# VectorE weighs two expert pairs behind the next turn's logit products, and GpSimd's logit products run a turn ahead

## The edit

Pair 2 of chunk k-3 is weighed in turn k between the first logit product and its reduction, pair 3 between the second one and its reduction. GpSimd's product gets a buffer of its own, and for turn k+1 it is made in turn k after the value product, ahead of the second normalisation. GpSimd's wait for the summed values of the turn before now stands ahead of its value product.

```diff
+        plast = sb("plast", [P, CH * KW * D])
...
         def logit_products(eng, k, i):
             u = ap_of(...)
-            return eng.tensor_tensor(products(i), u, window(D, zall, k * CH, i, 0), ALU.mult)
+            out = products(i) if i < ND - 1 else plast[:, :].rearrange("p (t k d) -> p t k d", t=CH, k=KW)
+            return eng.tensor_tensor(out, u, window(D, zall, k * CH, i, 0), ALU.mult)
...
+            def last_products(k):
+                if k > 0:
+                    pool.wait_ge(sm_ready, k)
+                pool.wait_ge(uv_saved, upto(k, 2) * CH)
+                apart(pool, zs_ready, upto(k, 3), True)
+                logit_products(pool, k, ND - 1).then_inc(sp_ready, 1)
+
             def turn(k):                                     # GpSimd
-                if has(k, 0, NCH - 1):
-                    if has(k, 1, NCH):
-                        pool.wait_ge(av_done, k)
-                    pool.wait_ge(uv_saved, upto(k, 2) * CH)
-                    apart(pool, zs_ready, upto(k, 3), True)
-                    logit_products(pool, k, ND - 1).then_inc(sp_ready, 1)
+                if k == 0:
+                    last_products(0)
                 if has(k, 3, NCH + 2):
                     summed(k - 3)
...
                 if has(k, 0, NCH - 1):
                     pool.wait_ge(uv_saved, upto(k, 3) * CH)
                     apart(pool, at_ready, k + 1, True)
+                    if has(k, 1, NCH):
+                        pool.wait_ge(av_done, k)
                     value_products(pool, k, ND - 1).then_inc(apl_ready, 1)
+                if has(k, 0, NCH - 2):
+                    last_products(k + 1)
                 if has(k, 0, NCH - 1):
                     apart(pool, var2, k + 1)
...
                 for i in range(ND):                          # VectorE, scores(k)
                     if i < ND - 1:
-                        after(own.add(logit_products(dve, k, i)))
+                        t = own.add(logit_products(dve, k, i))
+                        if k > 2:
+                            weigh(k - 3, 2 + i)
+                        after(t)
+                        t = own.add(dve.tensor_reduce(lg[:, :, KW * i:KW * i + KW], products(i), AX.X, ALU.add))
                     else:
                         dve.wait_ge(sp_ready, k + 1)
-                    t = own.add(dve.tensor_reduce(lg[:, :, KW * i:KW * i + KW], products(i), AX.X, ALU.add))
-                    if i == 0 and k > 2:
-                        weigh(k - 3, 3)
+                        t = own.add(dve.tensor_reduce(lg[:, :, KW * i:KW * i + KW], plast[...], AX.X, ALU.add))
...
                 if now:                                      # VectorE, turn(k)
                     scores(k)
                 elif k > 2:
+                    weigh(k - 3, 2)
                     weigh(k - 3, 3)
...
                 if now:
                     stats2(k)
-                if ex_:
-                    weigh(k - 2, 2)
```

More of the change, by code:

```diff
@@ L1171, in scores @@
                     if i < ND - 1:
-                        after(own.add(logit_products(dve, k, i)))
+                        t = own.add(logit_products(dve, k, i))
[3 more added lines that the diff above has]
+                        t = own.add(dve.tensor_reduce(lg[:, :, KW * i:KW * i + KW], products(i), AX.X, ALU.add))
                     else:
                         dve.wait_ge(sp_ready, k + 1)
-                    t = own.add(dve.tensor_reduce(lg[:, :, KW * i:KW * i + KW], products(i), AX.X, ALU.add))
-                    if i == 0 and k > 2:
-                        weigh(k - 3, 3)
+                        t = own.add(dve.tensor_reduce(lg[:, :, KW * i:KW * i + KW],
+                                                      plast[:, :].rearrange("p (t k d) -> p t k d", t=CH, k=KW),
+                                                      AX.X, ALU.add))
                 after(t)
```

## What the kernel has to compute

```python
h = concatenate([tokens(x), text(x_txt)], axis=1)          # 64 x 96 x 64
h = h + attention(layernorm(h))
h = h + experts(layernorm(h))

# attention, for dilation i in (1, 2, 3)
logits = einsum('bnc,bnkc->bnk', q, window(k)) * scale      # 3 neighbours
outs.append(einsum('bnk,bnkc->bnc', softmax(logits), window(v)))
# mean over the dilations, then @ Wproj + bproj

# experts
w, top_idx = softmax(top_2(xn @ Wr + br)) ; w_full = spread(w, top_idx)
for e in range(8):
    y = y + (gelu(xn @ W1[e] + b1[e]) @ W2[e] + b2[e]) * w_full[..., e, None]
```

## The kernel as it stood

| what | value |
|---|---|
| time, median of 3 (lowest to highest) | 490.99 us (489.65 to 493.02) |
| the profiled execution's own time | 490.77 us |
| its span | 488.9 us |
| busy: TensorE, VectorE, GpSimd, ScalarE | 362.9, 275.3, 222.3, 194.4 us |
| chain that ended last, shares | PE 41%, DVE 34%, POOL 8%, issue 7%, ACT 7% |
| of these, logit products on VectorE (L356) | 7% of the span |
| L356 on VectorE | 24 times, mean 1553 ns, busy 37.3 us |
| L1260 on VectorE | 48 times, mean 684 ns, 29.0 us idle before them, released by L944 |

### Its profile

One profiled execution on the slowest core, in us unless ns is written; L12 is line 12 of the kernel. 1 busy time (PEld: TensorE's weight loads), 2 busy tenths in 40 slices (PEclk: granted clock), 3 DMA queues, 4 the chain that ended last, 5 costly groups with the idle time before them and its releaser, 6 DMA issues.

```text
span 488.9 us, 7173 instructions
## 1 busy us (share of the span) xinstructions
PE 362.9 (74%) x2484; PEld 229.7 (47%) x2484; DVE 275.3 (56%) x860; ACT 194.4 (40%) x406; POOL 222.3 (45%) x254
## 2 busy tenths in 40 slices
PE   2999978887673365488787878787887877868872
PEld 2988457787663124254343525252535342424320
DVE  1114134557644145867586777777786879695321
ACT  0200312233231442348464555556464625252651
POOL 6701001543463343634556474738383828181432
PEclk9999999688965556679999999999999999898997
DMA  6700223422000000000000000000000000000000
GB/s 241 221 1 1 80 96 154 162 84 82 3 1 0 1 0 0 1 0 1 1 11 1 13 0 13 1 11 1 11 1 12 0 12 1 11 0 12 12 5 16
DMA packets 7943, 15.60 MB, mean 32 GB/s; under 512 B 4004, under 2 KB 6052, under 8 KB 7396
## 3 DMA queue, kind: packets, MB, share of 16 engines
q1 hardware_dynamic: 5698, 14.59, 8.7%
q10 hardware_dynamic: 1698, 0.43, 0.4%
q0 software_dynamic: 512, 0.13, 0.2%
HBM read 13.51 MB, written 1.64 MB: 31 GB/s over the span
## 4 chain that ended last, share of the span: by engine, by line
PE 41%; DVE 34%; POOL 8%; issue 7%; ACT 7%; DMA 1%; SPq 0%; POOLq 0%; DVEq 0%; ACTq 0%
PE PS L727 37%; DVE img L356 7%; DVE lg L1175 6%; POOL rt L444 5%; DVE img L360 5%; DVE img L1260 3%; PE PS L944 2%; POOL rt L442 2%; ACT reg L634 1%; DVE reg L1096 1%; DVE ss L1113 1%; DMA img<-in_img 1%; ACT img L664 1%; ACT zall L641 1%; DVE at L1192 1%
## 5 line engine op out<-in xcount | busy, mean ns | idle before, releaser
L664 ACT ACTIVATE img<-PS,b 128x512 f32<-128x512 f32 x96 | 60.4, 681 | 24.5 <-PE PS L727 24.4
L727 PE MATMUL PS<-z2T,w1g 64*128 64x512 f32 x192 | 54.5, 640 | 17.7 <-ACT img L664 17.7
L727 PE MATMUL PS<-img,w 128*64 128x512 f32 x192 | 52.2, 622 | 16.2 <-DVE img L1260 16.2
L727 PE MATMUL PS<-img,ident 128*128 128x256 f32 x216 | 57.2, 426 | 6.3 <-DVE img L360 4.5
L475 POOL TENSOR_SCALAR nm<-mm 128x4 f32<-128x4 f32 x24 | 6.6, 273 | 112.8 <-DVE mm L1217 99.1
L727 PEld LDWEIGHTS PS<-img,ident 128*128 128x128 f32 x216 | 45.4, 216 | 22.9 <-issue 14.2
L1260 DVE TENSOR_TENSOR img<-PS,wf 128x512 f32<-128x512 f32 x48 | 32.8, 684 | 29.0 <-PE PS L944 29.0
L672 ACT ACTIVATE img<-PS,b2c 128x512 f32<-128x512 f32 x48 | 32.9, 685 | 30.4 <-PE PS L727 30.4
L442 POOL TENSOR_SCALAR rt<-ss 128x8 f32<-128x8 f32 (+2 forms) x24 | 8.2, 342 | 78.4 <-DVE ss L1113 77.2
L944 PE MATMUL PS<-ident,img 128*128 128x128 f32 x192 | 31.3, 286 | 13.8 <-ACT img L672 13.8
L356 DVE TENSOR_TENSOR img<-reg,zall 128x768 f32<-128x768 f32 x24 | 37.3, 1553 | 6.9 <-ACT zall L641 6.9
(11 more groups left out here) (161 smaller groups left out, 682.3 us busy)
## 6 DMA issues: line engine op xcount, KB each, us to landing
img<-in_img SPq DMA_DIRECT2D x4, 1024.0 KB, 8.8
ids<-idrows SPq DMA_DIRECT2D x4, 960.0 KB, 4.3
zall<-idrows SPq DMA_DIRECT2D x4, 960.0 KB, 5.5
out<-hall SPq DMA_DIRECT2D x24, 64.0 KB, 2.0
w<-in_w SPq DMA_DIRECT2D x3, 256.0 KB
idg<-in_ids,tok POOLq DMA_INDIRECT x16
wqkvT<-in_wqkvT ACTq DMA_DIRECT2D x1, 144.0 KB
wbd<-in_wemb ACTq DMA_DIRECT2D x8, 2.0 KB
```

What stands on the lines that cost most here:

```text
L664: act.activation(hT[:, e % NHT, :, :], PS[:, 2 + e % 2, :].rearrange("p (t n) -> p t n", t=CH), ACT.Gelu, bias=b1[:, e:e + 1]).then_inc(h_ ...
L727: return pe.matmul(out, lhsT, rhs, start=start, stop=stop, skip_group_check=True)
```

## Forecast, written ahead of the run

It took waits between VectorE and TensorE to bound each turn from turn 3 on (23.55 us); nine turn boundaries at 1.45 us give 13.1 us less, so 478 us, range 469 to 487.

## Measured

New time over old: 0.9723, so faster.

The changed kernel takes 477.55 us (median of 4 runs, 474.99 to 479.58) against 491.31 us before (4 runs, 489.65 to 493.02). The ratio is 0.9723, with a 95% interval of 0.9686 to 0.9759: 13.8 us less. The four runs fall into two pairs, 475.0 and 475.7 us at a mean granted TensorE clock of 0.911 and 0.907, and 479.4 and 479.6 us at 0.898, and the one that was profiled is of the slower pair; its span of 477.8 us lies 11.1 us under the span before.

What follows compares the result with a forecast made beforehand.

Steps and rivals of the forecast that it cites:

- the longer leg: From turn 3 on: TensorE's own list with ScalarE's part, about 22.1 us a turn, once pair 0 is weighed 1.45 us earlier.
- VectorE's leg: VectorE's share of the waits between VectorE and TensorE in a turn, claimed to lose all 2.42 us of the first logit product.
- the ring: From turn 3 on, VectorE waits 2.29 us for TensorE's pair 2, TensorE 1.45 us for VectorE's pair 0; a turn lasts 23.55 us.
- spare: About 1 us a turn, to cover what is lost where the second logit product now meets GpSimd's sums.
- the forecast 13.1 us: Gain over nine turn boundaries (chunks 0 to 8) at 1.45 us each; 21.8 us at most if TensorE also shortened.
- The way to the other side: Pairs 2 and 3 inside the scores: VectorE waits, GpSimd delays products and pair 0; 494 us, slower given a 0.06 chance.

## Looking back

### Why the prediction was right

**The main cause, measured.** In a full turn (turns 3 to 8, in which every stage runs) TensorE waited 1.45 us, at the second matmuls of expert pair 2, for VectorE to weigh pair 0, because VectorE came late from the scores. With the change it waits 0.17 us, and the turn is 1.28 us shorter (23.55 to 22.27 us): the wait that went is the turn that went. Six such turns gave 7.9 us of the 11.1 us between the profiled spans. Neither part does it alone. With VectorE's order alone the wait is 0.76 us, the turn 22.87 us and the kernel 485.15 us; with GpSimd's product made a turn ahead alone they are 0.91 us, 23.00 us and 485.07 us; with both the kernel takes 477.55 us.

**The mechanism was right.** It was forecast that the first logit product would move into VectorE's wait for pair 2 and cost about 0.95 us there instead of 2.42; it took 0.93. It was forecast that GpSimd's product would do no harm where it goes, into VectorE's idle time ahead of the attention's addition: in full turns it stretches a small routing instruction to 1.82 us, and 0.99 us of idle time is left behind it. It was forecast that TensorE, with ScalarE's part, would then be the longer leg at about 22.1 us; with pair 0 also weighed ahead of the routing a turn lasted 22.04 us with no VectorE instruction in its chain.

**The mis-sized step: VectorE's leg.** The prediction had VectorE's way through the ring lose all 2.42 us, about 1 us more than the 1.45 us that TensorE waited, and took that as spare for whatever the second product would lose. From the weighing of pair 2 to that of pair 0 it went from 13.58 us (356.50 to 370.08) to 12.31 us (348.71 to 361.02): it lost 1.27 us. These are the rows of before:

```profile
356.50 0.69 DVE L1260 TENSOR_TENSOR img<-PS,wf 128x512 f32<-128x512 f32 x1 [2.29 <-PE PS L944]
...
364.08 0.43 DVE L1182 TENSOR_TENSOR lg<-lg,mx 128x36 f32<-128x36 f32 x1
...
370.08 0.68 DVE L1260 TENSOR_TENSOR img<-PS,wf 128x512 f32<-128x512 f32 x1
```

The second logit product rose from 0.95 to 1.56 us and the softmax's subtraction from 0.43 to 0.77 us, both beside GpSimd's sums. The meetings moved; they didn't end. Two waits are new as well, which the prediction didn't have: 0.25 us for ScalarE's tanh and 0.24 us for TensorE's routing logits. With the third logit reduction left out VectorE only waited longer for the tanh, 1.59 us, so in that run a lighter list didn't bring pair 0 forward. The last 0.17 us of TensorE's wait stayed since pair 0 stood behind the routing in VectorE's list; with pair 0 ahead of it they were gone.

**The count of turns was wrong too.** The prediction took nine turns at 1.45 us, 13.1 us. The wait of 2.29 us ahead of pair 2 stands at seven turn boundaries, not nine, for the late turns have no projection between; and in turn 9, the seventh, TensorE still waited 1.77 us for pair 0, against 1.88 before. The gain was given back there: VectorE waits 1.25 us for the tanh instead of 0.30, GpSimd no longer waits for ScalarE, its run-ahead product follows its value product at once, and VectorE's small subtraction ahead of pair 0 takes 1.07 us instead of 0.17. The turn even grew, from 23.98 to 25.56 us, for TensorE was busy 20.61 us in it instead of 18.93, at a granted clock of 0.93 instead of 1.00. Before and after (window, its length, busy time of TensorE, its weight loads, VectorE, ScalarE and GpSimd, granted clock, DMA share, GB/s):

```profile
376.11:400.09 23.98, 18.93 (x90) 9.73 (x90) 17.91 (x51) 11.79 (x24) 12.12 (x11) 1.00 0.02 5
```
```profile
367.05:392.61 25.56, 20.61 (x90) 10.89 (x90) 17.76 (x51) 11.79 (x24) 11.91 (x11) 0.93 0.02 5
```

**What closed the gap to the forecast 13.1 us.** Turn 1 fell from 19.66 to 17.14 us: VectorE had stood 1.54 us at its third reduction for GpSimd's product, which is now ready.

```profile
201.82 0.95 DVE L1175 TENSOR_REDUCE lg<-img 128x12 f32<-128x768 f32 x1 [1.54 <-POOL img L356]
```

The granted clock was 0.65 there before and 0.70 after, and TensorE was busy 0.9 us less, so about 1.6 of the 2.5 us are that wait. It went with GpSimd's part: the turn is 17.34 us with that alone and 19.86 us with VectorE's order alone. The prediction didn't price this. It wasn't all kept: turn 2 rose from 19.95 to 21.28 us, at a granted clock of 0.92 instead of 1.00. The late turns gave 2.1 us. These rows show the stretch of turns 9 to 11 in the same way, before, after, and with pair 0 ahead of the routing:

```profile
376.11:448.00 71.89, 55.22 (x246) 28.84 (x246) 54.98 (x154) 31.19 (x62) 35.35 (x31) 0.95 0.03 6
```
```profile
367.05:436.82 69.77, 56.27 (x246) 29.41 (x246) 51.46 (x154) 31.18 (x62) 32.90 (x30) 0.93 0.03 6
```
```profile
365.30:426.27 60.97, 51.63 (x246) 26.66 (x246) 50.28 (x153) 30.85 (x62) 32.93 (x30) 1.00 0.03 7
```

A clock of 0.93 or 0.95 says that a part of the stretch ran at the lower of the two levels; the six full turns ahead of it ran at 1.00 before and after, with TensorE busy most of the time. The late turns became 2.1 us shorter although TensorE was busy 1.05 us longer in them at the lower clock, and its waits for pair 0 there fell by 1.1 us in all (1.88, 2.62 and 2.61 us before, 1.77, 2.57 and 1.67 us after). What else shortened them, and how much the edit would give there at one clock, these runs don't settle. So 478 us came out by a per-turn gain 0.17 us too large and a count of turns too high, made up for by turns that weren't priced: the mechanism was right, the close hit was luck. No single run took that time either; two took 475 and two 479.5 us.

**The way to the other side.** It was feared that pairs 2 and 3 inside the scores would make VectorE wait for TensorE. VectorE does wait 1.45 us for pair 2, but TensorE's own leg ends last there, and the wait was 2.29 us before. It was also feared that the products and pair 0 would fall on GpSimd instructions under way, at up to 1.5 us each: the second product did, for 0.61 us, and pair 0's weighing took 0.68 us as before.

### What to carry to other kernels

Where two engines wait for each other once a turn, a cut on one of them is worth at most what the other waits for it: 2.42 us were offered, 1.45 us were to be had, 1.28 us came. Work without a dependency on a wait belongs ahead of it in program order, and whatever an engine on the ring is waiting for belongs ahead of work that nobody awaits, as pair 0 ahead of the routing showed. Moving one engine's instruction shifts which instructions run side by side for the whole turn, so read the new neighbours before counting the gain.

### What the runs showed of the hardware

In these traces a VectorE tensor_tensor with both inputs in SBUF stood until a GpSimd instruction under way was done: the 768-element product took 0.93 us alone, 1.56 and 1.88 beside a GpSimd sum, 2.10 and 2.42 beside a GpSimd product; a 32-element one went from 0.18 to 1.82 us. One scaling of 4 elements on VectorE, with a single input tensor, did so too: with pair 0 weighed ahead of the routing it took 1.63 us instead of 0.15 beside GpSimd's run-ahead product. It works the other way too: GpSimd's 4-element scaling took 0.77 us instead of 0.23 when it began 0.25 us behind VectorE's product. The weighing of a pair, with one input in PSUM, took 0.68 us in the middle of a 2.19 us GpSimd product, and the logit reductions of 768 elements 0.93 to 0.96 us in every run.

The Trainium skill, page "SBUF — State Buffer", section "Who interferes with whom", says that a VectorE instruction with two SBUF inputs contends with a GpSimd one that reads SBUF, that the first to start keeps the shared ports for its whole length, and that one with at most one SBUF input outside the two-port modes doesn't contend. The traces here agree, with the numbers above; whether the scaling of 4 elements ran in such a mode no trace shows.

Unexpected was that less work made the loop slower: with a 0.94 us reduction left out of VectorE's list a full turn grew from 22.27 to 22.97 us. The time saved became a longer wait for ScalarE's tanh, and VectorE's two value products then took 3.11 us instead of 1.83 beside GpSimd's; this is read from the trace and no further run tested it.
